# State-space scan on eight cores: which engine copies a chunk's sums, which engine adds the two sweeps, and where ScalarE's table set is loaded

**Profiler page.** The page is one execution under the profiler, slowest core; times in us unless marked ns, Lnnn a source line. Parts: engine busy times, 40 slices in busy tenths (PEclk is TensorE's granted clock), DMA queues, the critical chain, the costliest instruction groups (busy, mean ns, idle before and its releaser), DMA issues. The chain is left out here.

```text
span 1356.8 us, 48448 instructions; the slowest of 8 cores (1327.4 to 1356.8 us)
## 1 busy us (share of the span) xinstructions
PE 1251.5 (92%) x20796; PEld 896.7 (66%) x20796; DVE 1075.4 (79%) x1576; ACT 813.6 (60%) x1974; POOL 795.0 (59%) x597
## 2 busy tenths in 40 slices
PE   6999999999798999999999989999999899998896
PEld 3366655544344888888888778888888787534352
DVE  8568856745394999999999999999999999544655
ACT  0557744447235867667768667667677675254654
POOL 5022234320203989989889999999999899400000
PEclk9969999999897999999999999999999999987776
DMA  7076000000116545555545555565565563100000
GB/s 196 0 187 148 2 2 2 1 2 0 36 24 139 140 129 133 130 128 145 135 129 135 144 130 133 138 142 131 134 143 133 132 140 90 37 0 1 1 0 18
DMA packets 27421, 121.76 MB, mean 90 GB/s; under 512 B 5748, under 2 KB 12516, under 8 KB 26776
## 3 DMA queue, kind: packets, MB, share of 16 engines
q1 hardware_dynamic: 27208, 118.66, 35.8%
HBM read 104.19 MB, written 13.65 MB: 87 GB/s over the span
## 5 line engine op out<-in xcount | busy, mean ns | idle before, releaser
L1371 DVE TENSOR_TENSOR_SCAN H<-A,PS 128x454 f32<-128x454 f32 x672 | 677.7, 1076 | 19.7 <-PE PS L1115 18.1
L1305 POOL TENSOR_TENSOR H<-H,CR 128x896 f32<-128x896 f32 x336 | 645.5, 1945 | 57.5 <-DVE H L1371 53.5
L1115 PE MATMUL PS<-DGB,DUT 56*64 56x112 f32 x10752 | 619.6, 260 | 30.6 <-issue 17.1
L1115 PEld LDWEIGHTS PS<-DGB,DUT 56*64 56x64 f32 x10752 | 547.5, 131 | 104.7 <-issue 83.5
L1127 PE MATMUL PS<-H,WP 64*64 64x224 f32 x5376 | 606.0, 364 | 8.8 <-issue 8.3
L1242 ACT ACTIVATE A<-DL,Aneg 128x448 f32<-128x448 f32 x672 | 384.2, 657 | 0.5 <-issue 0.2
L1127 PEld LDWEIGHTS PS<-H,WP 64*64 64x64 f32 x5376 | 295.4, 131 | 11.8 <-issue 8.1
L1250 ACT ACTIVATE A<-H 128x4 f32<-128x4 f32 x168 | 33.6, 203 | 124.9 <-DVE H L1371 124.8
L679 DVE SCALAR_TENSOR_TENSOR LED<-Vp,WP,LED 96x448 f32<-96x448 f32 x91 | 68.7, 755 | 1.5
L574 PE MATMUL PS<-Vp,DG 96*96 96x448 f32 x154 | 66.7, 558 | 0.0
L1239 ACT ACTIVATE A<-hc 128x12 f32<-128x12 f32 x48 | 10.8, 226 | 83.2 <-DVE H L1371 55.2
(11 more groups left out here) (289 smaller groups left out, 1717.1 us busy)
## 6 DMA issues: line engine op xcount, KB each, us to landing
CR<-c_rows SPq DMA_DIRECT2D x112, 448.0 KB, 4.7
DGB<-b_diagonals SPq DMA_DIRECT2D x112, 392.0 KB
b_diagonals<-zeros SPq DMA_DIRECT2D x7, 1568.0 KB
M<-in_masks_dram SPq DMA_DIRECT2D x1, 1715.0 KB, 16.2
WP<-in_packed_dram SPq DMA_DIRECT2D x1, 1562.0 KB, 17.4
XPF<-in_x_dram SPq DMA_DIRECT2D x1, 1176.0 KB, 10.3
xg_save<-XG SPq DMA_DIRECT2D x1, 1176.0 KB, 5.6
XG_again<-xg_save SPq DMA_DIRECT2D x1, 1176.0 KB, 7.4
```

Source lines behind the costliest of these rows:

```text
L1115: ins = pe.matmul(b_pair(n, pair, side(h))[:, :, FIRST + TB * i:FIRST + TB * i + TB], DUT[r, KS * (z % 2) + k, at_t, :], DG[r, n // GROUP ...
L1305: pool.tensor_tensor(h, h, CR[:, g % N_ROWS, :, HT * half:HT * half + HT], ALU.mult).then_inc(c_up, 1)
L1371: dve.tensor_tensor_scan(h[:, s], a[:, s], flat[:, base(n, pair):base(n, pair) + 2 * SEG], 0.0, ALU.mult, ALU.add).then_inc(scanned, 1)
```

**Old kernel.**

| | before |
|---|---|
| time, median of 2 runs | 1353.91 us (1346.87 to 1360.95) |
| time of the profiled execution | 1358.58 us |
| its span (slowest core; cores 1327.4 to 1356.8) | 1356.8 us |
| mean granted TensorE clock of the cores | 0.946 to 0.972 |
| busy: TensorE / VectorE / ScalarE / GpSimd | 92% / 79% / 60% / 59% |
| 543 to 596 us (first sweep): TensorE, VectorE, ScalarE, GpSimd busy | 52.29, 50.92, 37.81, 49.02 us |
| 1020 to 1073 us (second sweep): the same | 47.67, 50.22, 36.27, 48.98 us |
| delta pass on VectorE (L1342) / delta*u on GpSimd (L1296) | 608 ns / 1146 ns |
| ScalarE's table loads in the whole kernel | 9 of 1283 ns, the last at 1332.2 us |
| the chain that ended last, at the start of the last stage | TensorE from 1332.21 to 1338.76 us, then VectorE |

**Computes.**

```python
def step(h, inps):
    u_t, dt, B_t, C_t = inps
    dA = jnp.exp(dt[:, :, None] * A)
    h = dA * h + (dt * u_t)[:, :, None] * B_t[:, None, :]
    y = jnp.einsum('bdn,bn->bd', h, C_t) + Dv * u_t
    return (h, y)
...
xl = jnp.swapaxes(jnp.concatenate([flat, flat, flipped, flipped], axis=1), 1, 2)
...
y1, y2 = y[:, 0], y[:, 1]                      # pixels in order
y3, y4 = y[:, 2][:, :, ::-1, ::-1], y[:, 3][:, :, ::-1, ::-1]   # turned back
yh = y1 + y2 + y3 + y4
```

**Patch.** In the scan the copies of the sums go from VectorE (`add_y`) to ScalarE (`keep_y`). In the first sweep each bank is copied by two 64-partition instructions that exchange the halves. In the second sweep TensorE begins each bank with the first sweep's output, reversed, through the identity (`begin_y`), so that one reversed copy to YF is left. Besides, the load of ScalarE's table set at the start of the four last stages is dropped.

```diff
-                        first = z >= NSC and g == 0 and half == 0 and j == 0 and k != 1
...
-                                            H[side(h), m % GROUP, j, FIRST:FIRST + HT], start=first, stop=last)
+                                            H[side(h), m % GROUP, j, FIRST:FIRST + HT], start=False, stop=last)
...
-                    def times_d(z, k):
+                    def begin_y(z, k):
 
                         for h in range(2):
-                            pe.matmul(PS[side(1 - h), Y_BANK[k], 0:SW], DD[side(h), TILE_OF[k], :], pixels(U, z, k)[side(h), :],
-                                      start=True, stop=False)
+                            y = PS[side(1 - h), Y_BANK[k], 0:SW]
+                            if z < NSC:
+                                pe.matmul(y, DD[side(h), TILE_OF[k], :], pixels(U, z, k)[side(h), :], start=True, stop=False)
+                            else:
+                                pe.matmul(y[:, ::-1], w("ident", 64 * h, 64 * h + 64)[side(h), :], pixels(YF, z, k)[side(h), :], start=True, stop=False)
...
                                 at_least(pe, y_kept, 2 * (zm - 1) + (Y_BANK[km] - Y_BANK[0]) + 1)
-                                if zm < NSC:
-                                    times_d(zm, km)
+                                begin_y(zm, km)
...
                 @block.scalar
+                    def keep_y(z, b):
+
+                        act.wait_ge(summed, STEPS * z + STEPS - 1 + b)
+                        y, o = PS[0:128, Y_BANK[2 * b], 0:SW], pixels(YF, z, 2 * b)
+                        if z < NSC:
+                            nc.scalar.activation(o[side(0), :], y[side(1), :], ACT.Copy)
+                            nc.scalar.activation(o[side(1), :], y[side(0), :], ACT.Copy).then_inc(y_kept, 1)
+                        else:
+                            nc.scalar.activation(o, y[:, ::-1], ACT.Copy).then_inc(y_kept, 1)
...
                         carry(g, 0)
                         carry(g, 1)
+                        if at_g == 0 and z > 0:
+                            keep_y(z - 1, 0)
...
+                        if at_g == 0 and z > 0:
+                            keep_y(z - 1, 1)
                         carry(g, 2)
...
+                    for b in range(2):
+                        keep_y(2 * NSC - 1, b)
...
                 @block.vector
-                    def add_y(z, b):
-                        dve.wait_ge(summed, STEPS * z + STEPS - 1 + b)
-                        y, o = PS[0:128, Y_BANK[2 * b], 0:SW], pixels(YF, z, 2 * b)
-                        if z < NSC:
-                            dve.tensor_copy(o, y).then_inc(y_kept, 1)
-                        else:
-                            dve.tensor_tensor(o, y[:, ::-1], o, ALU.add).then_inc(y_kept, 1)
...
-                        if z > 0 and st in Y_DVE:
-                            add_y(z - 1, Y_DVE.index(st))
...
-                    for b in range(2):
-                        add_y(2 * NSC - 1, b)
...
         def linear_attention(X, l):
...
                 @block.scalar
-                    ln_table(act)
                     ln_act(act, XM, SQ, "eps5")
...
         def quantised_ffn(X, l, result=None):
...
                 @block.scalar
-                    ln_table(act)
                     ln_act(act, XM, SQ, "eps5", chunks, width)
```

More of the change, by code:

```diff
@@ L965, in scan @@
                 DELTA_DVE, DU_POOL = (8, 11, 15), (8, 11, 15)
-                Y_DVE = (1, 2)
                 TURN_B_PE = 4
```

**Effect.** New time over old: 0.984, so faster.

The changed kernel took 1333.12 us (median of 11 runs) against 1355.15 us for the kernel before on the same chips (10 runs). The ratio is 0.984, with a 95% interval of 0.978 to 0.990, so the kernel became faster by 22 us of the medians, 1.6%; the interval leaves open whether it is more than 2%. Runs disturbed by a slower die are left out of the ratio.

A forecast was written before the change was run, and what follows sets the result against it. VectorE was taken to hold the scan's chain, with GpSimd nearly as full and TensorE tight in the first sweep. A scan gain of 17.5 us, less up to 2 us for added matmuls, gave 1338 us, range 1323 to 1352 us.

The forecast's parts named there:

- the floor of a chunk: Scan: GpSimd needs 50.1 us a chunk and VectorE still 50.2 us, so a chunk can't go below about 50.3 us.
- the split between the sweeps: Scan: 1.4 us gained a chunk in the first sweep and 1.1 us in the second, seven chunks each.
- 35 us at most, but it can't all be kept: Scan, VectorE: 17 us of copies and 18 us of waits for TensorE's last sums removed, only partly kept as gain.
- In the first sweep some of the gain returns as a wait for TensorE: First sweep: TensorE is busy 52.3 of 53 us and VectorE already waits for it, so some gain returns as waiting.
- The sum of the two sweeps: Whole scan: 7 x 1.4 us plus 7 x 1.1 us, a gain of 17.5 us.
- TensorE's added matmuls may show by 2 us: Second sweep: two more pairs of 448-column matmuls a chunk, about 1 us; 2 us of this may show.
- ScalarE's copies should hide: First sweep: two half-height copies, about 2.6 us a chunk, should hide in ScalarE's 124.8 us idle ahead of its carries.
- The table loads: nothing: Last four stages: four loads of 1.28 us lie beside the first centring matmuls, so dropping them gains nothing.
- The strongest case against: Both sweeps: TensorE paces, waits move to scans unchanged, added matmuls cost about 1 us in seven chunks; 1361 us.

**Why the prediction held, and which of its terms were off.**

The change took two copies a chunk off VectorE in the selective scan, gave them to ScalarE, let TensorE add the two sweeps, and dropped four table loads. The kernel went from 1355.15 to 1333.12 us, ratio 0.984 (0.978 to 0.990). The forecast was 1338 us from 1353.91 us, with a gain of 17.5 us in the scan, of which 2 us might be lost to added matmuls. The mechanism held; the floor of a chunk and the split between the sweeps didn't, and that the sum came so near is partly luck.

**Main cause: shown.** The scan became 19.2 us shorter (763.6 to 744.4 us, mean of eight cores), since VectorE lost 28 copies, each 0.52 to 0.54 us of its time, and the waits ahead of them. With the copies left on VectorE but made one step later, so that most of the wait went, the scan was 7.9 us shorter (755.7 us); the other 11 us came only when the copies left VectorE as well. With only the first sweep's copies moved it was 7.7 us shorter (755.9 us), and the second sweep was as long as before (306.3 us).

**"35 us at most, but it can't all be kept": held.** The prediction counted the copies and the waits ahead of them as the most that could come back. VectorE gave up about 15 us of copies (28 of 0.53 us) and 18 us of waits, and 19 us of that were kept. In the first sweep its wait for TensorE ahead of the scans grew by 9.4 us, from 4.5 to 13.9 us.

**"In the first sweep some of the gain returns as a wait for TensorE": held.** TensorE is busy for 48.3 of 49 us there, and the scans wait for it in most of the eight steps of a chunk in which it also makes the next chunk's projection: 2.28 us a step there, 1.99 us where they don't wait. With two of the four projection matmuls a chunk left out, the first sweep went from 317.5 to 306.6 us.

**The floor of a chunk: the term that was mis-sized.** The prediction put 50.1 us a chunk on GpSimd and 50.2 us on VectorE, called 50.3 us the floor, and so allowed the second sweep 1.1 us a chunk and the first 1.4 us. Measured, it is the other way round: 12.2 us over six chunks of the second sweep, about 2.0 us a chunk, and 5.8 us over six of the first, about 1.0 us. A chunk of the second sweep takes 49.2 us (from 930.21 to 979.39 us), with VectorE busy for 49.00 of 49 us and GpSimd for 48.87. The 50.1 us multiplied the *mean duration* of a product, 1.945 us, by 24, but instructions that follow each other overlap: 14 products stand in 26.71 us of the changed kernel's trace, 1.91 us each. VectorE's sum had the like fault on a smaller scale: 1.01 us a scan is the average over both sweeps and all starts after a wait, while 30 scans in a row take 29.81 us, 0.994 us each, and a delta pass between scans takes 0.52 us of VectorE's time and not 0.61. The Trainium skill has this overlap for ScalarE ("ScalarE: Activation LUTs", section "What ACT_TABLE_LOAD costs"): two activations in a row overlap by about 93 ns. The trace agrees: twelve decays take 6.82 us, 568 ns each, beside a mean of 657 ns. Counted by such distances, GpSimd's own work for a chunk is 24 x 1.91 and 3 x 1.10 us, 49.1 us (an estimate from these rows), just under VectorE's 49.2: both floors lie lower than forecast, and next to each other.

**The sum of the two sweeps: near by luck.** From one sweep's first scan to the next sweep's, all seven chunks, the first sweep gave 5.4 us where 9.8 were forecast (378.1 to 372.7 us), and the second 13.4 us where 7.7 were (359.4 to 346.0 us, to the last scan): two errors of opposite sign, which left the sum of 17.5 us near the measured 19.2 by luck.

**"TensorE's added matmuls may show by 2 us": they didn't.** In the second sweep TensorE also begins each bank with the first sweep's output, four matmuls a chunk. The profile has two records of 0.535 us for each (56 over seven chunks), and two matmuls run side by side, so that a pair takes about 0.9 us (853.59 to 854.50 us) and a chunk's two pairs nearly twice the 1 us forecast. VectorE runs there without a gap, so nothing of them lies on its path. That was read from the trace and not tried apart.

**"ScalarE's copies should hide": held.** ScalarE took four half-height copies of 0.54 us a chunk in the first sweep, 2.2 us where 2.6 were forecast, and two whole ones in the second. Its idle time ahead of its carries (the copies of the state from one half of a chunk to the next) fell from 124.8 to 88.1 us, and VectorE's scans waited 1.8 us in all for its decays.

**"The table loads: nothing": held.** With the four loads put back the last four stages took 115.8 us together, and 116.1 us without, on the cores with the higher clock. The first Square of the first stage starts 1.66 us after the stage's first matmul with the load and without, and the load's 1.28 us end before its input is ready. The ratio, 0.988 (0.983 to 0.992) with the loads, overlaps the changed kernel's and can't tell 0 from 4 us. The Trainium skill ("ScalarE: Activation LUTs", section "What ACT_TABLE_LOAD costs") states 1283 ns for a load, and all nine loads of the kernel before have that length.

**The strongest case against**, TensorE pacing both sweeps for 1361 us, was wrong for the second sweep, where it is busy for 46 to 47 of 49 us and VectorE without a gap. In the first sweep the wait did move to the scans, but not unchanged: 9.4 us of it came back, where VectorE had given up 8.9 us of waits and some 7 us of copies.

**What to carry to other kernels.**

Work taken off an engine is worth its full length only in the stretches where that engine has no gaps; look at each stretch, and ask which engine the time goes to next. Take a floor from the start-to-start distance of instructions in an unbroken row, not from the mean of one multiplied by their number. A wait for another engine's last result may be removed by asking for the result one step later: here that alone gave about 8 of the scan's 19 us, for one changed constant. Before a sum is called right, compare its parts with the stretches: here two of them were off by 4 to 6 us, in opposite directions.

**What was not expected of the hardware.**

- Instructions of VectorE, ScalarE and GpSimd that follow each other without a wait overlap by 0.04 to 0.09 us: scans of mean 1076 ns stand 994 ns apart, decays of mean 657 ns stand 568 ns apart, products of mean 1948 ns about 1910 ns.
- The last four stages take one of a few fixed lengths on each core, with the granted clock: the first is 29.3, 31.0, 32.2 to 32.7, 34.8, 36.1 or 38.4 us over the profiled executions of these kernels, and in that of the kernel before it is 31.0 us on the four cores with a granted clock of 0.87 to 0.90 from 1165 to 1330 us, and 36.1 or 38.4 us on the four with 0.74 to 0.78. The last stretch of the run differs with it, by up to 18 us between cores of one execution (168.2 and 186.7 us before), about as much as the whole change gave, so the sweeps were compared stretch by stretch.
- A first sweep made 10.9 us faster by less work on TensorE (half of the projection left out) was followed by a second sweep that was 4.6 us slower with the same instructions. No run here tells why.
